# Second stage of an attention and mixture-of-experts kernel: two x buffers, one bank for both halves, the router in portions

### What does this kernel compute?

```python
def reference(x, ctx, ssm_kernel, D, gate_w, w_gate, w_up, w_down, sw_gate, sw_up, sw_down):   # x: 16 x 256 x 512
    x = x + xattn(ctx, ctx, layernorm(x), ssm_kernel, D, head_dim=8)     # long convolution, 32 heads
    h = layernorm(x).reshape(-1, 512)                                     # 4096 tokens, 32 tiles of 128
    scores = softmax(h @ gate_w)                                          # 8 experts
    topk_w, topk_idx = top_k(scores, 2)
    routed = sum over the 2 experts e of a token: topk_w * ((silu(h @ w_gate[e]) * (h @ w_up[e])) @ w_down[e])   # 352 wide
    shared = (silu(h @ sw_gate) * (h @ sw_up)) @ sw_down                  # 704 wide, two halves of 352
    return x + routed + shared
```

### What was edited?

The router leaves the end of the first stage. It is cut into portions that VectorE runs at the end of steps 0 to 7 of the second stage; its scratch lies in the buffers of the last two experts' weights, and the indirect DMAs start at step 7, four a step. The second stage no longer uses the class of the first: it has two buffers for x, a PSUM bank pair `ps_y` of its own in which both halves of a tile are summed, so that the result is added once a tile, and another order on VectorE: the low part of the previous half first, then the result, the hidden product, and the work on the weights. The pieces of weights begin at steps 0, 2, 4, 6 and then one at each step from 8 to 27; load and maximum belong to the same step, and the scale and both parts to the next.

```diff
 def window(...):
-        shared = SharedTiles(nc, c, s, "s_", first, shared_parts, shared_scales, ident, ps_g, ps_u, xT_dram, x2_dram, 2, 1, 1)
-        at = lambda n: -(-3 * E * n // (steps - 2))
+        x = sb("x", [P, 2, 2, LB, P], F16)
+        x2 = sb("x2", [P, L])
+        ps_g, ps_u, ps_y, ps_r = ([psum(f"ps_{n}{b}", [P, 512]) for b in range(2)] for n in "guyr")
+        spare = [a[:, E - 2:E, :, :].rearrange("p e c f -> p (e c f)").bitcast(F32) for a in routed_w[1][0:2]]
+        router = Router(nc, c, s, logits, slots, tops, tile_expert, ps_r[0], ps_r[1], spare)
+        begins = lambda n: 2 * n if n < 4 else n + 4
+        EXP_STEP, COUNT_STEP, PLACED_STEP = 1, 4, 7
         def piece_at(what, step):
-            step -= {"load": 0, "peaks": 1, "reduce": 1, "scale": 2, "high": 2, "low": 2}[what]
-            return [divmod(n, 3) for n in range(at(step), min(at(step + 1), 3 * E))] if step >= 0 else []
+            step -= {"load": 0, "peaks": 0, "reduce": 0, "scale": 1, "high": 1, "low": 1}[what]
+            return [divmod(n, 3) for n in range(3 * E) if begins(n) == step]
         # SyncE
+            def load_x(p):
+                if p >= 2:
+                    sp.wait_ge(up_done, 2 * p - 2)
+                sp.dma_start(x[:, p % 2, ...], xT_dram[rows(p), :]).then_inc(x_loaded[p % 2], 16)
+            def load_x2(p):
+                if p >= 1:
+                    sp.wait_ge(stored, 16 * p)
+                sp.dma_start(x2[:, :], x2_dram[rows(p), :]).then_inc(x2_loaded, 16)
+            def store(p):
+                sp.wait_ge(y_done, p + 1)
+                sp.dma_start(x2_dram[rows(p), :], x2[:, :]).then_inc(stored, 16)
...
+            for k in range(1, steps + 3):
+                split.load(sp, k)
+                if k % 2 == 0 and k // 2 + 1 < tiles:
+                    load_x(k // 2 + 1)
+                p = (k - 3) // 2
+                if k % 2 == 1 and 0 <= p < tiles:
+                    store(p)
+                    if p + 1 < tiles:
+                        load_x2(p + 1)
         # GpSimd
+            router.draw(pool)
             for step in range(steps + 2):
-                for t in range(2 * step, min(2 * step + 2, TILES)):
-                    for k in range(2): (indirect DMA of slot k of tile t)
+                split.reduce(pool, step)
+                if step == PLACED_STEP:
+                    pool.wait_ge(placed, 1)
+                if step >= PLACED_STEP:
+                    for k, t in todo[4 * (step - PLACED_STEP):4 * (step - PLACED_STEP) + 4]: (the same indirect DMA)
-                split.reduce(pool, step)
         # TensorE: as before gate(k), turn_h(k - 1), up(k), down(k - 1) in each step
+            def up(k):
+                if k >= 2:
+                    pe.wait_ge(hid_done, k - 1)
+                project(k, 1, ps_u[k % 2], up_done)
+            def down(k):
+                p, u = divmod(k, 2)
+                if u == 0 and p >= 2:
+                    pe.wait_ge(y_done, p - 1)
+                pe.wait_ge(hT_done, k + 1)
+                (9 matmuls into ps_y[p % 2], start at the first of u == 0, stop at the last of u == 1)
         # VectorE
             for step in range(steps + 3):
-                (hidden of step - 1)
+                if 1 <= step <= steps:
+                    low(step - 1)
+                if step >= 3 and step % 2 == 1 and (step - 3) // 2 < tiles:
+                    result((step - 3) // 2)
+                if step < steps:
+                    hidden(step)
                 split.scale_of(dve, step)
-                (low of step - 2)
                 split.peaks_of(dve, step)
-                (result of step - 2, for each half)
                 split.low_of(dve, step)
+                if step in routing:
+                    routing[step]()
```

More of the change, by code:

```diff
@@ L254, in __init__ @@
         self.ps_before, self.ps_whole = ps_before, ps_whole
-        sb = lambda n, sh, dt=F32: c.enter_context(nc.sbuf_tensor("r_" + n, sh, dt))
         sem = lambda n: c.enter_context(nc.semaphore("r_" + n))
-        used = [0]
-        self.done = [0]
+        left = [(a, a.shape[1]) for a in scratch]
+        self.done = 0
         def room(*shape):
-            at, size = used[0], math.prod(shape)
-            used[0] += size
-            flat = scratch[:, at:at + size]
+            size = math.prod(shape)
+            k = min(k for k, (_, free) in enumerate(left) if free >= size)
+            a, free = left[k]
+            left[k] = (a, free - size)
+            flat = a[:, free - size:free]
             names = "abc"[:len(shape)]
@@ L274, in __init__ @@
         self.mask = room(TILES, E)
[L275 to L278, removed]
+        self.expert_no = room(E)
+        self.before = room(P)
+        self.ones = room(P)
+        self.goes_on = room(E, TILES)
         self.totals = room(E, TILES)
         self.sums = room(E, TILES)
-        self.starts = sb("starts", [P, TILES])
+        self.starts = room(TILES)
         self.full = room(E, TILES)
@@ L288, in __init__ @@
         self.slot_f = room(2, TILES)
-        self.tile_no = sb("tile_no", [P, NT])
+        self.tile_no = room(NT)
         self.passed = room(NT, E - 1)
         self.passed_n = room(NT)
+        self.room = room
         self.drawn = sem("drawn")
@@ L324, in count, with then @@
         pe.matmul(self.ps_whole[:, 0:N], self.ones[:, :], m, start=True, stop=True).then_inc(self.counted, 1)
+    def then(self, dve, ins):
+        self.done += 1
+        ins.then_inc(self.step, 1)
+        dve.wait_ge(self.step, self.done)
     def subtract_top(self, dve):
[L327 to L335, removed]
+        TILES, E = self.TILES, self.E
+        logits = self.logits
+        each = lambda a: bass.AP(a.tensor, a.offset, [a.ap[0], [1, TILES], [0, E]])
+        self.then(dve, dve.tensor_reduce(self.top[:, :], logits[:, :, :], AX.X, ALU.max))
+        dve.tensor_tensor(self.shifted[:, :, :], logits[:, :, :], each(self.top[:, :]), ALU.subtract).then_inc(self.exp_ready, 1)
@@ new lines, in softmax, with pick @@
+    def softmax(self, dve):
+        TILES, E = self.TILES, self.E
+        each = lambda a: bass.AP(a.tensor, a.offset, [a.ap[0], [1, TILES], [0, E]])
+        dve.wait_ge(self.exp_done, 1)
+        self.then(dve, dve.tensor_reduce(self.top[:, :], self.scores[:, :, :], AX.X, ALU.add))
+        self.then(dve, dve.reciprocal(self.first[:, :], self.top[:, :]))
+        self.then(dve, dve.tensor_tensor(self.rest[:, :, :], self.scores[:, :, :], each(self.first[:, :]), ALU.mult))
+    def pick(self, dve, k):
+        TILES, E = self.TILES, self.E
+        tops = self.tops
@@ L337, in subtract_top @@
         each = lambda a: bass.AP(a.tensor, a.offset, [a.ap[0], [1, TILES], [0, E]])
         all_tiles = lambda a: bass.AP(a.tensor, a.offset, [a.ap[0], [0, TILES], [1, E]])
[L340 to L344, removed]
-        N = TILES * E
[L346 to L386, removed]
+        dve.wait_ge(self.drawn, 7)
@@ new lines, in pick @@
+        self.then(dve, dve.tensor_reduce(tops[:, k, :], self.rest[:, :, :], AX.X, ALU.max))
+        self.then(dve, dve.tensor_tensor(self.equal[:, :, :], self.rest[:, :, :], each(tops[:, k, :]), ALU.is_equal))
+        self.then(dve, dve.tensor_scalar(self.equal[:, :, :], self.equal[:, :, :], -float(E), float(E), ALU.mult, ALU.add))
+        self.then(dve, dve.tensor_tensor(self.equal[:, :, :], self.equal[:, :, :], all_tiles(self.expert_no[:, :]), ALU.add))
+        self.then(dve, dve.tensor_reduce(self.first[:, :], self.equal[:, :, :], AX.X, ALU.min))
@@ new lines, in pick, with tile_ends @@
+        self.then(dve, dve.tensor_tensor(self.chosen[:, k, :, :], all_tiles(self.expert_no[:, :]), each(self.first[:, :]), ALU.is_equal))
+        if k == 0:
+            self.then(dve, dve.scalar_tensor_tensor(self.rest[:, :, :], self.chosen[:, k, :, :], -4.0, self.rest[:, :, :], ALU.mult, ALU.add))
+        if k == 1:
+            dve.tensor_tensor(self.mask[:, :, :], self.chosen[:, 0, :, :], self.chosen[:, 1, :, :], ALU.add).then_inc(self.mask_ready, 1)
+    def tile_ends(self, dve):
+        TILES, E = self.TILES, self.E
+        N = TILES * E
@@ L392, in place @@
                                     ALU.mult, ALU.add))
         count = self.sums[:, :, TILES - 1:TILES]
[L395 to L398, removed]
@@ L405, in place @@
[L405 to L410, removed]
+        self.then(dve, dve.tensor_tensor(self.full[:, :, :], bass.AP(count.tensor, count.offset, [count.ap[0], [TILES, E], [0, TILES]]),
+                               bass.AP(self.starts.tensor, self.starts.offset, [self.starts.ap[0], [0, E], [1, TILES]]), ALU.is_gt))
@@ new lines, in tile_ends, with rows_of @@
+        self.then(dve, dve.tensor_reduce(self.tiles_of[:, :], self.full[:, :, :], AX.X, ALU.add))
+        self.then(dve, dve.tensor_tensor_scan(self.ends[:, :], self.ones[:, 0:E], self.tiles_of[:, :], 0.0, ALU.mult, ALU.add))
```

(224 more changed lines are left out.)

28 lines of the change are left out of this document (8 added, 20 removed).

### Where does the old version spend its time?

One profiled execution on the slowest core, in us unless ns is written; L12 is line 12 of the kernel. 1 busy time (PEld: TensorE's weight loads), 2 busy tenths in 40 slices (PEclk: granted clock), 3 DMA queues, 4 the chain that ended last, 5 costly groups with the idle time before them and its releaser, 6 DMA issues. The chain is left out here.

```text
span 1526.9 us, 28984 instructions
## 1 busy us (share of the span) xinstructions
PE 1211.9 (79%) x8222; PEld 908.5 (59%) x8223; DVE 880.9 (58%) x1885; ACT 553.4 (36%) x928; POOL 660.2 (43%) x678
## 2 busy tenths in 40 slices
PE   0364799999999999845777877699999999999300
PEld 0354798988988988523544555466666666666200
DVE  1375788888888887254454554344444444444255
ACT  2232544544545442212222222244444444444200
POOL 1456777777777774025552000222222222221375
PEclk9876899999999999968999999899999999999755
DMA  4242445545555453213443433122222222222599
GB/s 123 60 107 68 131 141 171 151 141 168 151 158 154 142 158 104 83 59 71 113 99 106 124 124 96 61 84 82 84 84 86 83 82 82 82 82 76 168 389 351
DMA packets 96880, 186.25 MB, mean 122 GB/s; under 512 B 13309, under 2 KB 21701, under 8 KB 96837
## 3 DMA queue, kind: packets, MB, share of 16 engines
q1 hardware_dynamic: 82724, 145.65, 31.5%
q0 software_dynamic: 14112, 40.06, 8.4%
HBM read 124.54 MB, written 61.12 MB: 122 GB/s over the span
## 5 line engine op out<-in xcount | busy, mean ns | idle before, releaser
L1265 PE MATMUL e_ps_gu<-gu_hi,e_xT 128*128 x1152 | 282.6, 314 | 0.0
L823 PE MATMUL a_ps_y<-a_kv_hi,a_toep_hi 128*128 128x288 f32 x640 | 206.1, 322 | 48.7 <-issue 42.7
L823 PE MATMUL a_ps_y<-a_kv_lo,a_toep_hi 128*128 128x288 f32 x640 | 194.5, 304 | 0.0
L823 PE MATMUL a_ps_y<-a_kv_hi,a_toep_lo 128*128 128x288 f32 x640 | 194.5, 304 | 0.0
L761 POOL TENSOR_TENSOR a_halves<-a_prods 128x512 f32<-128x512 f32 x128 | 163.5, 1289 | 70.3 <-DVE a_quarters L1030 46.9
L749 POOL TENSOR_TENSOR a_kv_lo<-a_kv,a_kv_hi 128x2304 fp32r<-128x2304 f32 x32 | 166.3, 5196 | 45.1 <-ACT a_kv_hi L907 36.8
L1265 PE MATMUL e_ps_gu<-gu_lo,e_xT 128*128 x576 | 180.8, 314 | 0.0
L1240 POOL COPY e_row_at<-slot_row 128x1 uint32 x72 | 27.0, 376 | 310.4 <-PE e_ps_x L1257 283.8
L823 PEld LDWEIGHTS a_ps_y<-a_kv_hi,a_toep_hi 128*128 128x128 f32 x640 | 126.7, 198 | 52.4 <-issue 51.0
L1265 PEld LDWEIGHTS e_ps_gu<-gu_hi,e_xT 128*128 128x128 f16 x1152 | 113.1, 98 | 53.0 <-issue 0.4
L1357 DVE SCALAR_TENSOR_TENSOR e_hid<-e_ps_gu,scales,e_gated 128x352 f32<-128x352 f32 x72 | 42.0, 584 | 172.7 <-PE e_ps_gu L1265 172.7
(11 more groups left out here) (199 smaller groups left out, 2902.5 us busy)
## 6 DMA issues: line engine op xcount, KB each, us to landing
y_sorted<-e_y SPq DMA_DIRECT2D x72, 256.0 KB, 2.0
a_c_in<-in_ctx SPq DMA_DIRECT2D x32, 256.0 KB, 4.0
a_x_in<-in_x SPq DMA_DIRECT2D x32, 256.0 KB, 4.0
a_toep_hi<-kpad SPq DMA_DIRECT2D x32, 256.0 KB, 3.6
a_toep_lo<-kpad SPq DMA_DIRECT2D x32, 256.0 KB, 4.3
a_x_again<-in_x SPq DMA_DIRECT2D x32, 256.0 KB, 3.4
x_rows<-a_x SPq DMA_DIRECT2D x32, 256.0 KB, 4.3
xn_rows<-a_xn SPq DMA_DIRECT2D x32, 256.0 KB, 4.3
```

The lines of the kernel that those rows point to most:

```text
L823: mm = pe.matmul(out, w[:, u, t], m[:, u, r, :].rearrange("p b n -> p (b n)"), start=(ib == 0 and k == 0), stop=(ib == lb and k == 2))
L1265: mm = pe.matmul(out, xT[:, u, a, kb, :], b[:, bass.ds(e, 1), kb, k * F:(k + 1) * F].rearrange("p a f -> p (a f)"), start=(kb == 0 and n = ...
```

### How long did it take before?

| what | us |
|---|---|
| measured median | 1534.66 |
| profiled execution: its own time | 1528.67 |
| profiled execution: span | 1526.9 |
| PE (TensorE) busy | 1211.9 (79%) |
| DVE (VectorE) busy | 880.9 (58%) |
| ACT (ScalarE) busy | 553.4 (36%) |
| POOL (GpSimd) busy | 660.2 (43%) |
| 655 to 674: PE busy, DVE busy | 2.08, 15.24 |
| 674 to 966: PE busy, DVE busy | 210.42, 146.40 |

### What did the forecast say?

TensorE at 6.5 us a step, but a weight-load loop of 8.6 us in 20 steps: start 658, plus 52, 172 and 32, ends at about 914 instead of 960, 46 us less, so 1488 us; range 1462 to 1508.

### Faster or slower?

The edit saved 2.7% of the run time.

The changed kernel took 1491.72 us (median of four runs, 1488.7 to 1498.11) and the kernel before, on the same chip, 1533.79 us: a ratio of 0.9734, 95% interval 0.9686 to 0.9783, or about 41 us less. Its profiled execution took 1491.16 us with a span of 1489.4 us.

What follows compares the result with a forecast made beforehand.

Steps and rivals of the forecast that it cites:

- TensorE's work alone: Second stage, 32 steps: with only TensorE in the way, 32 x 6.5 = 208 us instead of 305, kernel about 1440.
- a loop: Steps 8 to 27, two raw weight buffers: landing 5.1, maximum up to 1.81, low part 1.67, together 8.6 us a step.
- 172 had been put down: Second stage, steps 8 to 27: 20 steps of 8.6 us each, 172 us.
- a way in which all is lost: SyncE's store wait also delays weight loads, some 5 us in ten steps: about 1538 us; chance within 0.5%: 0.03.
- The router's portions: First 8 steps of the second stage: portions fit in the slack, steps stay at 6.5 us, 52 in all.
- The 6.5 us a step: Second stage before: 286 us less 78.5 of two waits, over the 32 steps, as TensorE's work per step.
- The start: Start of the second stage's steps, put at about 658 us.
- The last steps: End of the second stage, after step 27: 5 steps of 6.5 us, 32 us.

### Why was the prediction right, and what it missed?

- The main cause of the outcome: the second stage, from the last operation of the first stage to its own end, fell from 305.0 to 263.2 us, and the end of the first stage (3.6 us later) and the stages behind (0.7 us longer) hardly moved. The router's 18.5 us alone on VectorE left the path, the one x buffer's waits inside the stage went, and the low part of the hidden state is computed while TensorE projects the next half. Each of the three counts: the changed kernel took 0.9734 and, run again, 0.9767 of the time of the kernel before, and with one part undone alone 0.983 (router in one piece), 0.9827 (one x buffer) and 0.9815 (low part later), or 7 to 15 us more.
- That the gain stops at 41 us, where TensorE's work alone was forecast to allow about 95, was put down to a loop: a weight load waits for the low part of the piece two before, the maximum for the load, the next low part for the maximum, 5.1 + 1.81 + 1.67 = 8.6 us a step from step 8 to 27. The steps took 172.3 us in all, 8.62 each, and 172 had been put down. Shown by run: with a third raw buffer, and the x2 load moved behind the next loads, 15 of these steps took 6.8 us each, where the changed kernel took 9.2 on the same chip; the stage took 233.5 us for 267.8, and the kernel 1458.74 us for 1493.9. In that same run the last four steps, on two buffers again, took 8.8 us.
- The exact match of 172 is partly luck. Two of the 20 steps came before the loop had closed and took 6.2 us each; the other 18 took 8.89, with 5.5 us on average from the issue of a load to its maximum where 5.1 had been put down. In a second trace of the changed kernel the 20 steps took 177.1 us.
- The prediction had a way in which all is lost: SyncE waits for the landing of a tile's store before it issues the next x2 load, and the next weight load stands behind that, for 5 us in each of ten steps on top of the loop. The wait is there (7.3 us, from 762.68 to 769.97), but it runs beside the loop: of the 18 weight loads of steps 10 to 27 it held three back, by 0.1 to 0.5 us each. It counted once the loop was opened: with the third buffer alone the ratio to the kernel before was 0.9614, and with the x2 load out of the way as well 0.9529.
- The router's portions were put down as free, in the slack of the first 8 steps. They cost 0.91 us a step: 6.93 us with them, 6.02 with the router in one piece ahead, 6.4 us over seven steps. The 6.5 us a step that stood for TensorE's pace (the stage before less two waits, over 32 steps) was too much for TensorE alone (6.02) and too little with portions.
- The start was put at 658 us and the first matmul came at 664.08: the first stage ended 3.6 us later in that execution, and TensorE then waited 6.0 us for the first x. The last steps took 27.4 us instead of 32. Together the end lay at 921.5 instead of 914 us, and the time 4 us over the forecast.
- The Trainium skill (Perfetto Trace Analysis, Optimization Strategy) says that the same gap repeating on the engine that should be saturated can mean that there is not enough buffer space for the next tile. The trace agrees: TensorE's wait for the low part of the hidden state, 43.8 us in 23 waits in the changed kernel, was 21.5 us in 14 on the same chip with one more raw buffer and the reordered queue.

### What carries over to other kernels?

When a change takes waits off the pacing engine, add up the slowest loop through a buffer as well (landing, plus what the consumer does to free the buffer again) and compare it per step with that engine's own work: here 8.6 us against 6.0, and the loop decided 20 of the 32 steps. Look in the issuing queue for a second wait of the same length, such as a store's landing ahead of an unrelated load; it shows no cost until the first is gone, and then takes over. Before adding up what each part of a change is worth, compare them on one chip: here the stage lengths of single traces from different chips gave 62 us for the three parts, and the ratios 26 to 41.

### What was not expected of the hardware?

TensorE's granted clock was lower in the changed kernel's loop than in most of the stage before, though the engine waited less in total. View of busy time by stretches, the kernel before and then the changed kernel (its second trace); columns: stretch, length, busy us and instructions of PE, PEld, DVE, ACT, POOL, then granted clock, DMA share, GB/s:

```profile
720.00:780.00 60.00, 44.59 (x254) 29.59 (x252) 32.29 (x59) 14.18 (x20) 34.16 (x34) 1.00 0.51 110
780.00:840.00 60.00, 44.02 (x240) 28.58 (x238) 30.30 (x62) 14.48 (x21) 20.46 (x21) 0.94 0.38 97
840.00:900.00 60.00, 47.05 (x265) 31.70 (x266) 35.25 (x67) 17.41 (x23) 4.09 (x6) 1.00 0.42 131
```

```profile
664.00:722.00 58.00, 53.01 (x309) 36.60 (x307) 40.71 (x89) 17.17 (x25) 5.61 (x8) 0.99 0.30 88
722.00:896.00 174.00, 137.35 (x713) 91.91 (x711) 97.89 (x189) 48.34 (x65) 88.84 (x81) 0.90 0.49 128
```

In the kernel before, waits of up to 1.65 us at each step left the clock at its upper level, 2.4 GHz, in the first and the third stretch. The second, with 0.94, holds one wait of 3.8 us for x, and the granted clock is down to 0.72 and 0.60 in the two slices of 5 us around and after its end (805 to 815 us). In the changed kernel's loop, with waits of up to 5.5 us, the mean of the stretch is 0.90, so a part of it ran at 1.2 GHz. In the first 8 steps, where TensorE waits little, it was 0.99. What the lower clock costs here was not measured.

Loads landed later where more was moved at a time: 704 KB took 5.1 us at the median in the kernel before, and 8.2 and 8.6 us (two kinds of matrix) with the third raw buffer and the x2 load moved back, in the steps with three buffers. From 722 to 840 us the DMA engines' busy share was 0.71, for 0.49 in the changed kernel on the same chip. That was mostly soon enough, as each load had a step more to land in. Which of the other transfers slow a load is not shown.
